# One packing transfer for the keys, batch 0's maxima ahead of pass 0, batch 1's products inside it

## The chip, the cores and the metric

The kernel runs on the 8 cores of one Trainium2 chip (two dies, cores 0 to 3 and 4 to 7). Every core executes the same program on four of the 32 batches; nothing is exchanged between cores. The metric is the device time in microseconds (us) of the slowest core, as a median over runs. A difference of less than 0.5%, some 2.6 us, can't be told from no change by a measurement of this kernel.

## What is computed

Two layers, each of a gated cross-attention to a long context and a gated feed-forward block:

```python
x = x + tanh(g_xattn[0]) * xattn_L0(layernorm(x), ctx, ctx)   # 16 heads of 8, 100 queries, 1444 keys
x = x + tanh(g_ffn[0])   * expert_attention(layernorm(x))     # 16 experts, gated, causal attention
x = x + tanh(g_xattn[1]) * xattn_L1(layernorm(x), ctx)
x = x + tanh(g_ffn[1])   * swiglu_moe(layernorm(x))           # router, top 2 of 8 experts, and a shared one

def xattn(q_in, ctx):          # per batch and head
    q, k, v = q_in @ Wq + bq, ctx @ Wk + bk, ctx @ Wv + bv
    return softmax(q @ k.T * 8 ** -0.5) @ v @ Wo + bo
```

x is (32, 100, 128), ctx is (32, 1444, 96), all float32.

## The kernel before, in words

A **pass** is the cross-attention of one batch in one layer: 8 passes, 0 to 7, on each core. A pass has 48 **units** (12 tiles of keys by 4 groups of four heads). For each unit PE multiplies packed queries and keys (`scores`, two matmuls, L1060), ACT takes the exponential (`probs`, L645), and PE multiplies by the values (`o_ps`, L1074).

Queries and keys are each split into three bf16 parts. The six useful products of parts lie in 96 rows (`Qp`, `Kp`: 48 + 32 + 16 rows), and three more rows carry minus the maximum of each query's scores, so that the exponential needs no further subtraction. That maximum is found ahead of the pass: PE forms 39 full products per batch (`slot<-k_r,Qm`, L980; 13 tiles of queries and heads by 3 thirds of the keys), ACT takes the rectified difference of two thirds (`over`, L625), and DVE takes the maxima (`mx`, L740 and L744). A transpose (T) and `shifts` (L758 to L762) turn them into the rows `mT`, which go through memory (`mscr`, L485) into `Qp` (L487).

The program is written in **steps** -2 to 8, and each engine's order is fixed by hand. In step s the units of pass s run, and between them the preparation of later batches: for batch s+2 the keys (K), the queries (X, Q) and the first 12 products (N, `EARLY = 12`); for batch s+1 the other 27 products (M), the values (V) and T. The tables `OTHERS`, `K_SPLIT_AT` and the like name the unit at which each piece stands. Steps -2 and -1 have no units of their own. All pieces share 4 PSUM banks, `slot`, in turn; PE fills a bank only when its reader four pieces earlier is done, and everything behind such a wait on PE, scores too, waits with it.

The keys of a batch go this way:

- PE forms them (L969), ACT moves them to `k32` (L580), DVE rounds them to `k_r` and to the first bf16 part (`high_keys`, L727, L724, L728), POOL makes the two other parts (`split_keys`, L517 to L522).
- SP writes the parts to memory (`write_keys`, `kscr`, L468); semaphore `k_out`.
- SP waits for `k_out` and packs them into `Kp` (`pack`, L462).
- The next batch's `high_keys` overwrites the first part, so its first cast waits for `k_out`. On DVE everything behind that cast waits too.

All transfers are issued by SP, in one queue, in the order in which its program stands: in a step first `pack` of the coming batch, then `shift_rows` of it, then `write_queries` and `write_keys` of the batch after it, then `prefetch` of the last stage's weights (steps 6 and 7). A wait of SP holds everything behind it.

After pass 7 the mixture of experts runs for the four batches at once, with weights that arrive in step 6 and are split into two parts during pass 7 (L666, from unit 10 on).

Of the kernel before, what the change touches and what calls it, by code (L numbers as in the profile page):

```python
# [97 lines left out]
SECOND_LATER, SOONER = 16, 38  # L98
# [7 lines left out]
XS_PARTS = 4  # L106
QM_PARTS = 4
# [23 lines left out]
USERS = _slot_users()  # L131
# [174 lines left out]
def pipeline(nc, env, ap, moe_w):  # L306
# [13 lines left out]
    with st:  # L320
# [58 lines left out]
        PACKS = 16 * 2 * PARTS  # L379
# [66 lines left out]
        with nc.Block() as block:  # L446
            @block.sync
            def _(sp):
                def pack(j):
# [9 lines left out]
                    sp.wait_ge(k_out, 16 * (j + 1))  # L459
                    for r, count in PARTS_AT:  # L460
                        src = kscr[nb, 0:count, :, 0:NK].rearrange("t (r g) n -> (t r) g n", g=PAIRS)
                        sp.dma_start(Kp[r:r + count * 2 * HD, nb, :, :], src).then_inc(pack_in[nb], 16)  # L462

                def write_keys(j):
# [3 lines left out]
                    sp.dma_start(kscr[j % 2, :, :, 0:NK].rearrange("t p n -> p t n"), ks[:]).then_inc(k_out, 16)  # L468
# [962 lines left out]
```

## Time and profile before

| | us |
|---|---|
| median of 3 runs | 522.94 (522.11 to 524.72) |
| the profiled execution | 521.49 |
| its span, first to last instruction of the slowest core (core 6) | 519.7 |
| spans of the other cores | 511.0 to 517.4 |
| start to the first score of pass 0 | 59.27 |
| pass 0, pass 1 | 44.8, 47.5 |
| passes 2, 3, 4 | 54.7 each |
| passes 5, 6, 7 | 49.5, 37.7, 32.8 |
| mixture of experts, to the end | 83.4 |

The profile is of one execution, and its rows are those of core 6. A pass runs from its first exponential to the next pass's; the last tiles of keys have 82 rows instead of 128, so the first 128-row `probs` after 82-row ones marks the start of a pass. PE is busy for 443.6 us (85%), DVE for 332.4, ACT for 303.3, POOL for 155.3.

### The profile page before, as it was taken

What the parts mean: (1) busy time and instruction counts of PE and PEld (TensorE: products, weight loads), DVE (VectorE), ACT (ScalarE), POOL (GpSimd) and SP (SyncE); (2) the same over time, 40 slices, a digit from 0 to 9 for tenths busy, and PEclk for the clock granted to TensorE, in tenths of its full rate; (3) what the DMA queues carried; (4) which work ended last, traced back from release to release, by engine and by line L of the source; (5) the groups of instructions that cost most, each with busy time, mean ns of one, the idle gap of its engine ahead of it and who ended that gap; (6) DMA issues with size and microseconds to landing.
All of it is one profiled execution on the core that took longest, in us unless ns stands there. A gap on an engine that the chain in (4) does not pass through costs nothing. (4 is left out here: it accounts for less than half of the span.)

```text
span 519.7 us, 13808 instructions; the slowest of 8 cores (511.0 to 519.7 us)
## 1 busy us (share of the span) xinstructions
PE 443.6 (85%) x5222; PEld 326.9 (63%) x5222; DVE 332.4 (64%) x980; ACT 303.3 (58%) x692; POOL 155.3 (30%) x151
## 2 busy tenths in 40 slices
PE   1795688998899899989898989999979696699996
PEld 0352466766686666767676767677656454577874
DVE  3888576767854887377738683778744303695663
ACT  0352465885765686458646765678758485463331
POOL 1635461233322523070506050422000040143510
PEclk9996587997999998999899989999989878599999
DMA  9848674177049104750276007900782940000000
GB/s 185 252 111 156 109 127 80 34 141 118 3 110 160 22 3 84 119 90 3 51 136 105 3 7 155 131 2 26 146 123 69 317 122 1 1 1 1 1 0 18
DMA packets 19008, 43.15 MB, mean 83 GB/s; under 512 B 4823, under 2 KB 5879, under 8 KB 18815
## 3 DMA queue, kind: packets, MB, share of 16 engines
q1 hardware_dynamic: 18943, 42.27, 40.9%
q8 instruction: 43, 0.70, 0.6%
q14 instruction: 22, 0.18, 0.1%
HBM read 32.04 MB, written 10.08 MB: 81 GB/s over the span
## 5 line engine op out<-in xcount | busy, mean ns | idle before, releaser
L645 ACT ACTIVATE probs<-scores 128x400 f32<-128x400 f32 (+1 forms) x384 | 177.4, 507 | 83.0 <-PE scores L1060 81.8
L980 PE MATMUL slot<-k_r,Qm 128*128 128x480 f32 (+1 forms) x312 | 142.5, 495 | 13.6 <-DVE mx L744 3.8
L1060 PE MATMUL scores<-Qp,Kp 99*128 99x200 bf16 (+1 forms) x768 | 125.9, 263 | 9.1 <-ACT probs L645 5.2
L740 DVE TENSOR_REDUCE mx<-slot 128x1 f32<-128x484 f32 x104 | 68.4, 658 | 74.6 <-PE slot L980 74.3
L1060 PEld LDWEIGHTS scores<-Qp,Kp 99*128 99x128 bf16 (+1 forms) x768 | 61.0, 106 | 56.8 <-issue 26.5
L1074 PE MATMUL o_ps<-probs,V 128*9 128x100 f32 (+1 forms) x3072 | 91.1, 264 | 0.0
L980 PEld LDWEIGHTS slot<-k_r,Qm 128*128 128x128 f32 x312 | 62.5, 208 | 25.8 <-DVE mx L744 9.6
L1074 PEld LDWEIGHTS o_ps<-probs,V 128*9 128x9 f32 (+1 forms) x3072 | 66.0, 95 | 20.0 <-ACT probs L645 8.4
L625 ACT ACTIVATE over<-slot 128x480 f32<-128x480 f32 x104 | 60.1, 578 | 19.0 <-PE slot L980 18.5
L744 DVE CUSTOM_DVE_ANT_0 over<-slot,over 128x480 f32<-128x480 f32 x104 | 67.8, 651 | 4.7 <-PE slot L980 4.2
L517 POOL TENSOR_TENSOR key_space<-key_space 128x480 f32<-128x480 f32 (+1 forms) x24 | 27.3, 1138 | 111.3 <-DVE key_space L728 111.3
L533 POOL TENSOR_TENSOR Qm<-q,columns 128x400 fp32r<-128x400 f32 x32 | 26.9, 868 | 110.8 <-DVE q L771 110.8
L969 PE MATMUL slot<-ctx,wkv 96*128 96x480 f32 (+1 forms) x48 | 26.2, 634 | 11.5 <-PEq L404 11.5
L974 PE MATMUL slot<-wkv,ctx 96*128 96x128 f32 (+1 forms) x192 | 31.8, 291 | 2.5 <-DVE mx L740 2.5
L1224 ACT ACTIVATE silu<-clip 128x400 f32<-128x400 f32 x33 | 17.7, 536 | 26.0 <-DVE clip L1271 25.8
L974 PEld LDWEIGHTS slot<-wkv,ctx 96*128 96x128 f32 (+1 forms) x192 | 29.1, 199 | 5.1 <-DVE mx L740 3.3
L587 ACT ACTIVATE V<-slot 128x256 f32<-128x256 f32 (+1 forms) x48 | 18.8, 392 | 18.5 <-PE slot L974 18.5
L522 POOL TENSOR_TENSOR key_space<-key_space 128x480 bf16<-128x480 f32 (+1 forms) x24 | 28.1, 1169 | 1.9
L519 POOL TENSOR_TENSOR key_space<-key_space 128x480 bf16<-128x480 f32 (+1 forms) x24 | 27.2, 1133 | 0.0
L1189 PE MATMUL y_ps<-hT,key_space 128*128 128x400 f32 x64 | 27.0, 508 | 0.0
L1284 DVE TENSOR_TENSOR hT<-silu,up_ps 128x400 f32<-128x400 f32 x29 | 16.5, 569 | 10.6 <-PE up_ps L1105 10.6
L580 ACT ACTIVATE key_space<-slot,columns 128x480 f32<-128x480 f32 (+1 forms) x24 | 15.8, 662 | 12.7 <-PE slot L969 12.6
(236 smaller groups left out, 604.4 us busy)
## 6 DMA issues: line engine op xcount, KB each, us to landing
kscr<-key_space SPq DMA_DIRECT2D x8, 1083.0 KB, 8.2
Kp<-kscr SPq DMA_DIRECT2D x8, 1083.0 KB
Kp<-kscr SPq DMA_DIRECT2D x8, 722.0 KB
expert_space<-in_f_wgu SPq DMA_DIRECT2D x1, 4096.0 KB, 17.2
Kp<-kscr SPq DMA_DIRECT2D x8, 361.0 KB
ctx<-in_ctxT SPq DMA_DIRECT2D x4, 541.5 KB, 15.0
expert_space<-in_f_w SPq DMA_DIRECT2D x1, 2048.0 KB, 19.7
Qp<-qscr SPq DMA_DIRECT2D x8, 150.0 KB
```

What stands on the lines that cost most here:

```text
L517: nc.gpsimd.tensor_tensor(kr[:, third], k32[:, third], ks[:, 0, third], ALU.subtract).then_inc(k_res, 1)
L519: nc.gpsimd.tensor_tensor(ks[:, 1, third], k32[:, third], ks[:, 0, third], ALU.subtract).then_inc(k_res, 1)
L522: nc.gpsimd.tensor_tensor(ks[:, 2, third], kr[:, third], ks[:, 1, third], ALU.subtract).then_inc(k_split, 1)
L625: done = nc.scalar.activation(over[:, (MT * j + tile) % 2, :], src[:, 0:NPAIR], ACT.Relu)
L645: nc.scalar.activation(probs[0:w, n % NP_], scores[0:w, n % NE, 0:QW], ACT.Exp).then_inc(exped, 1)
L740: now_read(nc.vector.tensor_reduce(mx[:, 0, i:i + 1], src[:, 0:CUT[1]], AX.X, ALU.max), step, kind, n)
L744: now_read(nc.vector.tensor_tensor_reduce(more, src[:, 0:NPAIR], more, 1.0, -3.0e38, ALU.add, ALU.max, mx[:, 1, i:i + 1]), step, kind, n)
L974: last = nc.tensor.matmul(slot[0:KW[t], c:c + D], ctx_sb[:, j % B, KS[t]:KS[t] + KW[t]], wv_sb[:, j // B, :], start=True, stop=True)
L980: last = nc.tensor.matmul(slot[:, 0:CUT[part + 1] - CUT[part]], rounded(Qm[:, j % 2, cols(i // NTH, P)]), rounded(k_r[:, j % 2, CUT[part]: ...
L1060: last = nc.tensor.matmul(scores[0:KW[n], unit % NE, cols(a, 2 * NQ)], Kp[0:ROWS + SH, nb, g, KS[n]:KS[n] + KW[n]], Qp[0:ROWS + SH, nb, co ...
L1074: last = nc.tensor.matmul(o_ps[32 * a:32 * a + HD + 1, cols(q, NQ)], V[0:KW[n], j % 2, n, 4 * q + a, :], probs[0:KW[n], unit % NP_, cols(a ...
L1189: nc.tensor.matmul(y_ps[:, 0:TOK], sdn if e == E else wdn[:, e, c, :], hT[:, k % NB, :], start=(k == 0), stop=(k == NC - 1)).then_inc(down ...
```

## The change

It has five parts.

- **Keys' scratch.** `kscr` gets six row blocks instead of three, one for each block of 16 rows of `Kp`. `write_keys` issues three transfers (3, 2 and 1 blocks; 1083, 722 and 361 KB) where it issued one (1083 KB). `pack` reads all 96 rows with one transfer of 2166 KB where it issued three (1083, 722 and 361 KB).
- **Step -1.** M and T of batch 0 stand at half their former unit, so T comes at unit 19 instead of 38, ahead of batch 1's keys (21 to 26) and queries (28, 30); the queries' normalisation begins at unit 20 instead of 16.
- **Batch 1's products.** `early_of(1)` is 0: the 12 products of batch 1 that stood at the end of step -1 move into step 0, which then holds all 39 of that batch, between units 0 and 33.
- **Loads.** The first block no longer loads the expert weights `f0_w` (2 MB) nor the contexts of all batches: `f0_w` is loaded in step 1 (PE waits for it in step 2 instead of step 0), batch 3's context in step 0. The clearing of `qscr` is issued ahead of the contexts.
- **The last stage's weights.** `prefetch(6)` stands ahead of `shift_rows(7)`, and the 4 MB of `wgu` come as eight transfers; SP waits for the scores of units 12, 15, ... 33 of pass 6 ahead of each.

```diff
-SECOND_LATER, SOONER = 16, 38
+SECOND_LATER, SECOND_LNQ, SOONER = 16, 20, 38
+HIDDEN_AT = [12 + 3 * e for e in range(E)]
+def early_of(j):
+
+    return 0 if j == 1 else EARLY
...
+    if step == STEPS[1] and kind in "MT":
+        return at // 2
...
-    users = [(k, i, place(step, k, i, at)) for k, i, at in USERS if INDEX[k](step) is not None]
+    users = [(k, i, place(step, k, i, at)) for k, i, at in (USERS_ALL if coming(step) == 1 else USERS)
+             if INDEX[k](step) is not None and (k != "N" or i < early_of(prep(step)))]
...
-        PACKS = 16 * 2 * PARTS
+        PACKS = 16 * (PARTS + 1)
...
-                sp.dma_start(ctx_sb[:, 1, :], ap["ctxT"][cols(1, DC), :]).then_inc(ctx_in[1], 16)
-                sp.dma_start(env["f0_w"], ap["f0_w"]).then_inc(experts_in, 16)
-                for b in range(2, B):
-                    sp.dma_start(ctx_sb[:, b, :], ap["ctxT"][cols(b, DC), :]).then_inc(ctx_in[b], 16)
                 sp.wait_ge(init, 2)
                 sp.dma_start(qscr.rearrange("b t r c -> (b t r) c"), Qp[0:ROWS, 0, 0:MROWS]).then_inc(q_clear, 16)
+                for b in range(1, B - 1):
+                    sp.dma_start(ctx_sb[:, b, :], ap["ctxT"][cols(b, DC), :]).then_inc(ctx_in[b], 16)
...
-                    sp.wait_ge(k_out, 16 * (j + 1))
-                    for r, count in PARTS_AT:
-                        src = kscr[nb, 0:count, :, 0:NK].rearrange("t (r g) n -> (t r) g n", g=PAIRS)
-                        sp.dma_start(Kp[r:r + count * 2 * HD, nb, :, :], src).then_inc(pack_in[nb], 16)
+                    sp.wait_ge(k_out, 16 * PARTS * (j + 1))
+                    src = kscr[nb, :, :, 0:NK].rearrange("t (r g) n -> (t r) g n", g=PAIRS)
+                    sp.dma_start(Kp[0:ROWS, nb, :, :], src).then_inc(pack_in[nb], 16)
...
-                    sp.dma_start(kscr[j % 2, :, :, 0:NK].rearrange("t p n -> p t n"), ks[:]).then_inc(k_out, 16)
+                    for r, count in PARTS_AT:
+                        t = r // (2 * HD)
+                        dst = kscr[j % 2, t:t + count, :, 0:NK].rearrange("t p n -> p t n")
+                        sp.dma_start(dst, ks[:, 0:count]).then_inc(k_out, 16)
...
-                        for dst, src in ((env["sgu_raw"], sgu), (env["sdn"], sdn),
-                                         (env["wgu_raw"], wgu.rearrange("e d f -> d e f"))):
-                            sp.dma_start(dst, src).then_inc(raw_in, 16)
+                        sp.dma_start(env["sgu_raw"], sgu).then_inc(raw_in, 16)
+                        sp.dma_start(env["sdn"], sdn).then_inc(raw_in, 16)
+                        for e in range(E):
+                            sp.wait_ge(scored, UNITS * step + HIDDEN_AT[e])
+                            sp.dma_start(env["wgu_raw"][:, e, :], wgu[e]).then_inc(raw_in, 16)
...
+                    if step == 0:
+                        sp.dma_start(ctx_sb[:, B - 1, :], ap["ctxT"][cols(B - 1, DC), :]).then_inc(ctx_in[B - 1], 16)
+                    if step == 1:
+                        sp.dma_start(env["f0_w"], ap["f0_w"]).then_inc(experts_in, 16)
+                    if coming(step) is not None:
+                        if step < PASSES - 1:
+                            prefetch(step)
                         shift_rows(coming(step))
...
-                        dve.wait_ge(k_out, 16 * j)
+                        dve.wait_ge(k_out, 16 * PARTS * j)
```

Where it moves instructions is seen in two places. The first is DVE in step -1. Before, the last cast of batch 1's keys (first row), batch 1's query (`q`, `qs`) and batch 0's last two tiles of maxima are mixed, and `mmax` of batch 0 comes behind them all:

```order
L728 CAST key_space<-key_space 128x480
L744 ISA over,mx<-slot,over 128x480 [waits slot3_read,slot2_full]
L744 ISA mx 128x1
L771 TENSOR_SCALAR q<-slot,columns 128x100 [waits q_out,qm_ok,slot0_full]
L776 CAST qs<-q 128x100 [waits slot0_read]
L777 TENSOR_TENSOR qr<-q,qs 128x100 [waits chain]
L740 TENSOR_REDUCE mx<-slot 128x1 [waits slot1_full]
L778 CAST qs<-qr 128x100 [waits chain]
L779 TENSOR_TENSOR qs<-qr,qs 128x100 [waits chain]
L744 ISA over,mx<-slot,over 128x480 [waits slot3_read,slot2_full]
L744 ISA mx 128x1
L748 TENSOR_REDUCE mmax<-mx 128x13 [waits slot2_read]
```

In the changed kernel (its lines there stand 9 to 19 higher) `mmax` and `mT` of batch 0 come first; the query's normalisation and the casts of batch 1's keys, the first of which waits for `k_out` of batch 0, follow:

```order
L767 TENSOR_REDUCE mmax<-mx 128x13 [waits slot0_read]
L777 TENSOR_SCALAR mT<-slot 13x128 [waits slot3_full]
L778 SCALAR_TENSOR_TENSOR mr<-slot,mT 13x128 [waits chain]
L780 CAST mT<-mr 13x128 [waits slot3_read]
L781 TENSOR_TENSOR mT<-mr,mT 13x128 [waits chain]
L275 BN_STATS q_stat<-x_sb 100x6 [waits slot2_read]
L276 BN_AGGR q_mv<-q_stat 100x2 [waits chain]
L280 TENSOR_SCALAR q_var<-q_mv 100x1 [waits chain]
L261 TENSOR_SCALAR q_bits<-q_var 100x1 [waits chain]
L746 CAST k_r<-key_space 128x484 [waits k_out,slot0_read]
```

Batch 0's maxima moved ahead of the wait for `k_out`; the wait itself stays. The second place is DVE at the start of step 0 in the changed kernel, from the last part of batch 1's queries on: two tiles of batch 1's maxima, then the cast of batch 2's keys, which waits for `k_out` of batch 1:

```order
L798 TENSOR_TENSOR qs<-qr,qs 128x100 [waits chain]
L759 TENSOR_REDUCE mx<-slot 128x1 [waits slot1_full,m_ready]
L763 ISA over,mx<-slot,over 128x480 [waits slot0_read,slot2_full]
L763 ISA mx 128x1
L759 TENSOR_REDUCE mx<-slot 128x1 [waits slot0_full]
L763 ISA over,mx<-slot,over 128x480 [waits slot3_read,slot1_full]
L763 ISA mx 128x1
L746 CAST k_r<-key_space 128x484 [waits k_out,slot3_read]
```

Before, five tiles of that batch (four of them from the 12 products of step -1) and half of a sixth stood ahead of that cast. So of batch 1's 13 tiles 11 now lie behind it, where 7 and a half lay. On PE, before, the product of unit 10 was the first to need a bank that DVE frees behind that cast; now it is one of unit 8.

## Rows read from the trace of the kernel before

**Rows 1.** Windows by stage: start:end, length, busy us of each engine, clock, DMA share, GB/s.

```profile
0.00:59.27 59.27, 33.00 (x96) 18.72 (x97) 42.02 (x109) 17.12 (x34) 28.52 (x36) 0.86 0.72 160
59.27:104.10 44.83, 40.92 (x529) 29.24 (x529) 30.10 (x77) 31.47 (x71) 13.91 (x13) 0.84 0.52 95
403.00:436.30 33.30, 26.93 (x506) 18.21 (x502) 7.56 (x35) 23.34 (x56) 5.86 (x4) 0.85 0.53 169
```

**Rows 2.** Timeline of the start (start, length, engine); one row of transfer landings.

```profile
2.50 0.42 SPq L411 DMA_DIRECT2D wqo<-in_wqo  x1
wqo<-in_wqo SPq DMA_DIRECT2D x1, 256.0 KB, 5.4
4.92 1.85 SPq L417 DMA_DIRECT2D expert_space<-in_f_w  x1
6.82 3.59 SPq L419 DMA_DIRECT2D ctx<-in_ctxT  x2
11.40 0.29 DVE L266 BATCH_NORM_STATS2 q_stat<-x_sb 100x6 f32<-100x128 f32 x1 [6.93 <-PEq L404]
```

**Rows 3.** Timeline, batch 0's keys up to pass 0's first score.

```profile
30.21 1.10 POOL L522 TENSOR_TENSOR key_space<-key_space 128x480 bf16<-128x480 f32 x1
31.34 0.41 SPq L468 DMA_DIRECT2D kscr<-key_space  x1
39.41 3.05 SPq L462 DMA_DIRECT2D Kp<-kscr  x3
59.27 0.49 PE L1060 MATMUL scores<-Qp,Kp 99*128 99x200 bf16 x2 [3.47 <-DMA Qp<-mscr]
```

**Rows 4.** Timeline, batch 1's keys up to batch 2's cast in pass 0.

```profile
39.49 0.41 DVE L727 CAST k_r<-key_space 128x484 fp32r<-128x484 f32 x1 [2.18 <-DMA kscr<-key_space]
45.02 3.35 POOL L533 TENSOR_TENSOR Qm<-q,columns 128x400 fp32r<-128x400 f32 x4 [13.71 <-DVE q L771]
57.22 1.09 POOL L522 TENSOR_TENSOR key_space<-key_space 128x480 bf16<-128x480 f32 x1
59.20 0.61 SPq L468 DMA_DIRECT2D kscr<-key_space  x1
68.05 0.41 DVE L727 CAST k_r<-key_space 128x484 fp32r<-128x484 f32 x1 [3.72 <-DMA kscr<-key_space]
69.41 0.48 PE L980 MATMUL slot<-k_r,Qm 128*128 128x480 f32 x1 [1.47 <-DVE mx L744]
```

**Rows 5.** Windows of the start's transfers and of pass 0.

```profile
16.00:18.00 2.00, 1.77 (x4) 0.93 (x4) 1.80 (x6) 0.17 (x2) 0.51 (x1) 1.00 0.99 396
32.00:37.00 5.00, 4.28 (x22) 3.04 (x21) 4.76 (x20) 2.55 (x7) 0.00 (x0) 1.00 0.92 240
60.50:65.50 5.00, 5.00 (x20) 2.99 (x20) 1.99 (x4) 4.08 (x9) 0.00 (x0) 0.72 1.08 214
68.20:82.00 13.80, 10.31 (x115) 7.32 (x119) 13.59 (x33) 7.30 (x18) 10.56 (x9) 0.82 0.96 155
82.00:88.00 6.00, 6.00 (x75) 4.78 (x67) 2.56 (x11) 3.35 (x8) 0.00 (x0) 0.56 0.33 44
```

**Rows 6.** Groups by line, from the page: busy us, mean ns, idle before.

```profile
L980 PE MATMUL slot<-k_r,Qm 128*128 128x480 f32 (+1 forms) x312 | 142.5, 495 | 13.6 <-DVE mx L744 3.8
L740 DVE TENSOR_REDUCE mx<-slot 128x1 f32<-128x484 f32 x104 | 68.4, 658 | 74.6 <-PE slot L980 74.3
L744 DVE CUSTOM_DVE_ANT_0 over<-slot,over 128x480 f32<-128x480 f32 x104 | 67.8, 651 | 4.7 <-PE slot L980 4.2
```

**Rows 7.** Timeline, starts of pass 1 and, last two rows, of pass 2.

```profile
102.08 0.55 SPq L468 DMA_DIRECT2D kscr<-key_space  x1
104.63 0.50 ACT L645 ACTIVATE probs<-scores 128x400 f32<-128x400 f32 x1 [0.51 <-PE scores L1060]
110.71 0.41 DVE L727 CAST k_r<-key_space 128x484 fp32r<-128x484 f32 x1 [0.97 <-DMA kscr<-key_space]
155.55 1.91 SPq L462 DMA_DIRECT2D Kp<-kscr  x3
164.64 0.41 DVE L727 CAST k_r<-key_space 128x484 fp32r<-128x484 f32 x1
```

**Rows 8.** Timeline of pass 7; the last stage's load.

```profile
415.15 0.42 ACT L666 ACTIVATE k_r<-expert_space 128x256 fp32r<-128x256 f32 x1 [3.03 <-DMA expert_space<-in_f_wgu]
```

More of the change, by code:

```diff
@@ L106, with _slot_users @@
 XS_PARTS = 4
+HIDDEN_AT = [12 + 3 * e for e in range(E)]
 QM_PARTS = 4
 PACE = 2
-def _slot_users():
-    late = MAXES - EARLY
-    users = [(M_START + n * (M_END - M_START) // (late - 1), "M", EARLY + n) for n in range(late)]
+def early_of(j):
+    return 0 if j == 1 else EARLY
+def _slot_users(early=EARLY):
+    late = MAXES - early
+    users = [(M_START + n * (M_END - M_START) // (late - 1), "M", early + n) for n in range(late)]
     users += [(N_START + n * (UNITS - N_START) // EARLY, "N", n) for n in range(EARLY)]
@@ L129 @@
 WEIGHED_AT = [[u for u in range(UNITS) if _weighed_at(u) == s] for s in range(2 * UNITS)]
-USERS = _slot_users()
+USERS, USERS_ALL = _slot_users(), _slot_users(early_of(1))
 STEPS = range(-2, PASSES + 1)
@@ L181, in users_of @@
 def users_of(step):
-    users = [(k, i, place(step, k, i, at)) for k, i, at in USERS if INDEX[k](step) is not None]
+    users = [(k, i, place(step, k, i, at)) for k, i, at in (USERS_ALL if coming(step) == 1 else USERS)
+             if INDEX[k](step) is not None and (k != "N" or i < early_of(prep(step)))]
     return sorted(users, key=lambda u: u[2])
 def product_of(j, n):
-    return (j - 2, "N", n) if n < EARLY else (j - 1, "M", n)
+    return (j - 2, "N", n) if n < early_of(j) else (j - 1, "M", n)
 def users_at(step, s):
@@ L493, in prefetch @@
                         sp.wait_ge(space_free, 1)
-                        for dst, src in ((env["sgu_raw"], sgu), (env["sdn"], sdn),
-                                         (env["wgu_raw"], wgu.rearrange("e d f -> d e f"))):
-                            sp.dma_start(dst, src).then_inc(raw_in, 16)
+                        sp.dma_start(env["sgu_raw"], sgu).then_inc(raw_in, 16)
[3 more added lines that the diff above has]
+                            sp.dma_start(env["wgu_raw"][:, e, :], wgu[e]).then_inc(raw_in, 16)
                     if step == 7:
-                        sp.wait_ge(k_out, 16 * PASSES)
+                        sp.wait_ge(k_out, 16 * PARTS * PASSES)
                         sp.dma_start(env["wdn"], wdn.rearrange("e (a f) c -> f e a c", a=FC)).then_inc(wdn_in, 16)
@@ L507, in _ @@
                         write_keys(prep(step))
-                    prefetch(step)
+                    if step == PASSES - 1:
+                        prefetch(step)
             @block.gpsimd
@@ L662, in _ @@
                             if s == WEIGHTS_AT[0]:
-                                act.wait_ge(raw_in, 48)
+                                act.wait_ge(raw_in, 16 * (2 + E))
                                 act.wait_ge(m_ready, PASSES)
@@ L732, in maximum @@
                     j = INDEX[kind](step)
-                    if n == PLAIN and step > STEPS[0]:
-                        dve.wait_ge(m_ready, prep(step))
+                    if n == PLAIN and j >= 1:
+                        dve.wait_ge(m_ready, j)
                     if part == DIFF:
@@ L945, in _ @@
                             begin("weights", route_batch(step))
-                        if s == LNQ_AT and prep(step) is not None and step > STEPS[0]:
+                        if s == (SECOND_LNQ if step == STEPS[1] else LNQ_AT) and prep(step) is not None and step > STEPS[0]:
                             begin("queries", normalise_queries(step))
@@ L1083, in _ @@
                         nc.tensor.matmul(o_ps[:, 0:FE], ones, ssq[:], start=True, stop=True).then_inc(sim_sum, 1)
+                    if expert_batch(step) == 0:
+                        pe.wait_ge(experts_in, 16)
                     if step == 0:
-                        pe.wait_ge(experts_in, 16)
                         pe.wait_ge(ones_in, 16)
@@ L1369, in build @@
                 "wdn": key_space[:, 0:E * FC * D].rearrange("p (e a d) -> p e a d", e=E, a=FC)}
-        env["scr"] = (nc.dram_tensor("kscr", (2, 3, P, NK_ROW), BF16).ap(), nc.dram_tensor("qscr", (2, PARTS, 2 * HD, MROWS), BF16).ap(),
+        env["scr"] = (nc.dram_tensor("kscr", (2, PARTS * (PARTS + 1) // 2, P, NK_ROW), BF16).ap(), nc.dram_tensor("qscr", (2, PARTS, 2 * HD, MROWS), BF16).ap(),
                       nc.dram_tensor("mscr", (2, SH, MPAD), BF16).ap())
```

## The prediction

> **What bounds the kernel now.** I read the windows cut at the passes first [rows 1]: pass 0 begins at 59.27 us, and in the 44.83 us of it no engine but PE is near full (40.92 us, at a mean clock of 0.84). The change touches the start, pass 0 and pass 7, so I followed these in the timeline, asking of each late instruction what it had waited for.
>
> Three waits stand out. First, nothing is computed until 11.40, when DVE's first instruction is released by the end of the first block; SP is issuing two contexts until 10.41 there (6.82 + 3.59), though the last weight that the engines ask for, `wqo`, has landed at 2.50 + 5.4 = 7.9 [rows 2]. Second, batch 0's keys: POOL ends their split at 30.21 + 1.10 = 31.31, the scratch write is issued at 31.34, `pack` can follow at 39.41, and the first score comes at 59.27 [rows 3]. Third, and this decides the change, the scratch also holds DVE. The first cast of a batch waits until the previous batch's parts are written out: batch 1's cast starts at 39.49, right behind the landing, and batch 2's, in pass 0, at 68.05, after 3.72 us of idle DVE that the scratch write of batch 1 ended [rows 4]. PE, waiting for banks that DVE frees, stands still for 1.47 us of it.
>
> So a scratch write is on the path twice before pass 0 has run 10 units. The first lets batch 1's casts begin, from which come batch 1's query, POOL's spreading of it at 45.02 and POOL's split until 57.22 + 1.09 = 58.31; the second write is issued at 59.20 [rows 4].
>
> **The start: earlier by 3.5.** Without `f0_w` and the last context SP ends its block near 6 us (three transfers of 0.42 us behind 4.46), and the engines then wait for `wqo` at 7.9 instead of 11.40: 3.5 us, with 0 as the other bound should another landing hold them. POOL's split of batch 0 then ends at 31.31 - 3.5 = 27.8.
>
> **The scratch write: 4.5 us dearer each time.** It takes 8.07 us from issue to landing (31.34 to 39.41). What is added is 1083 KB in two more transfers. In the window of the write the queue moved 240 GB/s, and 214 in that of the next one [rows 5]; at 240 the addition takes 4.5 us. The bounds are 2.7 us, at the 396 GB/s that loads reach at 16 to 18, and 8.1 us if the added bytes cost a whole write again. I take 4.5, since the row is of the same transfer. Batch 0's scratch thus lands at 27.8 + 8.1 + 4.5 = 40.4, 1.0 later than now: the earlier start is spent.
>
> **The packing transfer and T: nothing.** `pack` reads the same 2166 KB in one transfer. From its issue to the first score it was 19.9 us (39.41 to 59.27). If one transfer is no quicker than three, pass 0 begins at 40.4 + 19.9 = 60.3, and if it is quicker, earlier. T of batch 0 is ready well before. Neither matters, because of the next step.
>
> **Batch 1's keys and pass 0: 8.8 us later.** Batch 1's casts begin at 40.5. From there to POOL's spreading it was 5.5 us (39.49 to 45.02), with maxima of batch 0 in between that are now gone; I take 5.0 (bounds 3.5 and 5.5), so 45.5. POOL needs 13.3 us from there (45.02 to 58.31): 58.8, about when SP issued the write before. The write landed 8.85 us after its issue (59.20 to 68.05); with 4.5 more it lands at 72.15. Batch 2's cast starts at 72.2 instead of 68.05: 4.1 us later. Pass 0, begun at 60.3 or before, has by then scored the units up to 8, since 9 units at 44.83 / 48 = 0.93 us are 8.4 us, and PE waits for a bank. The lead that T and the pack gain ends here.
>
> Behind the cast, 36.6 us led to the first exponential of pass 1 (68.05 to 104.63 [rows 7]). What the cast now has behind it besides is 3.5 tiles of maxima. DVE pays 0.658 + 0.651 = 1.31 us for one [rows 6], 4.6 us together. It counts in full where DVE is the busy one, and from 68.2 to 82 DVE is busy 13.59 of 13.8 us [rows 5]. PE's side is no dearer: 10 products at 0.495 us, waits included, are 5.0 [rows 6]. Below, 0, were it all hidden; above, 4.6 and two units that PE is behind (8 instead of 10), 1.9. I take 4.6. In step -1 these products filled a wait for the packed keys, so taking them out there gives nothing back. Pass 1 begins at 72.2 + 36.6 + 4.6 = 113.4, 8.8 us later.
>
> **Pass 1: 3.2 us.** Batch 2's scratch write is issued 2.55 us ahead of pass 1 and batch 3's cast starts 6.1 us into it, after 0.97 us of idle DVE [rows 7]. With 4.5 added DVE idles 5.5 us. In pass 0 3.72 us of it cost PE 1.47, so the banks cover 2.25; that leaves 3.2 us (bounds 0 and 5.5). From pass 2 on the cast comes 9.1 us behind the landing (155.55 to 164.64 [rows 7]), more than 4.5, and nothing is lost. `f0_w`, loaded in pass 1, is needed a pass later.
>
> **Pass 7: 3.0 us back.** ACT waits 3.03 us for `wgu` at 415.15 [rows 8]. Loaded in pass 6 it is there. The bounds are 0 and about 5, since PE's clock stands at a mean of 0.85 in that pass [rows 1] and a gap less may raise it. SP's new waits for scores hold `shift_rows(7)` and the load of `wdn` behind them; the last is for unit 33 of 48, about 12 us before the end of a pass of 37.7 us, and `wdn` is asked for after pass 7.
>
> **The sum.** 8.8 + 3.2 - 3.0 = +9.0 us. The profiled execution took 521.49 us, 1.79 above its span; it becomes 530.5. The median of the runs is 1.45 above it, so I predict **532.0 us**.
>
> **Rival 1: the writes run as fast as loads, and the kernel ends faster.** If 2166 KB go at 396 GB/s they take 5.5 us, 1.0 more than the 4.5 of now. Batch 0's scratch lands at 36.9, batch 1's casts start at 37.0, POOL ends at 55.3, the second write lands at 65.2 and batch 2's cast is 2.9 us earlier than now. With half of the 4.6 us hidden under PE pass 1 begins 0.6 us earlier; its DVE wait of 0.97 + 1.0 is within what the banks cover; pass 7 gives 3.0. Sum -3.6: 519.3 by median. It decides at a cast of about 68.7, where all gains are used up. For it: the queue also carried the queries' pack at 32 to 37. Against it: at 60.5 to 65.5 the queue was full (share 1.08) at only 214 GB/s. Chance 0.20.
>
> The Trainium skill's page "HBM Reference" (Specifications) gives each core about 358 GB/s while both cores of a pair stream. By it 2166 KB would take an estimated 6.1 us, near this rival. The trace disagrees for these writes, with 240 and 214 GB/s.
>
> **Rival 2: pass 7 is held instead of helped.** The eight loads, 4.3 MB or 18 us at 240 GB/s, lie in the queue ahead of batch 7's shifts. If they are still moving at the end of pass 6, because the scratch write and the pack of batch 7 come first, pass 7 starts some 2 us late and loses what ACT's wait gave: 9.0 + 3.0 + 2.0 = +14, 537 by median. For it: one queue in order, and the added 1083 KB. Against it: the 12 us left. Chance 0.14.
>
> **How the numbers follow.** The forecast has 0.66; alone it spans 525 to 538, from 2.7 us per write and the products half hidden to 6 us per write or a fall of PE's clock such as at 82 to 88, where 6.0 us ran at 0.56 [rows 5]. Rival 1 spreads from 515 to 523, so it holds most of the faster cases and half of the unchanged ones. The range of 518 to 538 takes in the forecast's span, the better part of rival 1 and half of rival 2. Faster by over 0.5% (2.6 us, about what a measurement can tell): 0.18; within it 0.10; slower 0.72.
>
> **What the changed profile would show.** DVE's and PE's first instructions near 8 us; batch 0's pack issued near 40; pass 0's first score between 53 and 60, soon followed by a PE gap of 9 us or more that ends with a cast released by `kscr`, near 72; a cast in pass 1 that waits 5 us; passes 2 to 5 as long as before; no wait of ACT for `wgu` in pass 7. I am wrong if the three writes land less than 10 us after their issue, if POOL's split of batch 1 ends before 56, or if pass 0 has no such gap.

## The result and the profile after

The changed kernel takes 532.93 us (median of 4 runs, 529.95 to 536.29), against 522.53 for the kernel before in the same job (520.35 to 524.72). The ratio of its runs to those of before is 1.0226, with a 95% interval of 1.0175 to 1.0277: 10.4 us slower, where 9.0 were forecast. The profiled execution took 529.95 us, its span 528.2 on core 7. A core's passes differ by 1 to 3 us from its neighbours', so comparisons are made on means over the eight cores, from each core's marks in the two traces. One profile further down, of the kernel with another buffer, is of a slow run in which one die was longer than the other, and only cores 4 to 7 of it are read. The means:

| us, mean of 8 cores | before | after | difference | forecast |
|---|---|---|---|---|
| PE's first instruction | 11.3 | 9.9 | -1.4 | -3.5 |
| batch 1's first cast | 39.2 | 42.4 | +3.2 | +1.0 |
| batch 2's first cast | 67.2 | 73.4 | +6.2 | +4.1 |
| that cast to pass 1 | 35.9 | 37.9 | +2.0 | +4.6 |
| pass 1 begins | 103.1 | 111.2 | +8.1 | +8.8 |
| length of pass 1 | 47.5 | 51.1 | +3.6 | +3.2 |
| passes 2 to 5 | 213.1 | 213.0 | 0 | 0 |
| passes 6 and 7 | 68.8 | 67.7 | -1.1 | -3.0 |
| mixture of experts | 82.7 | 81.4 | -1.3 | 0 |
| end | 515.1 | 524.5 | +9.4 | +9.0 |

The windows of the slowest core (start:end, length, busy us of each engine, clock, DMA share, GB/s) are the start, passes 0, 1, 6 and 7, and stand against [rows 1]:

```profile
0.00:59.45 59.45, 28.09 (x87) 15.49 (x88) 36.19 (x97) 15.11 (x30) 26.68 (x35) 0.88 0.59 134
59.45:112.24 52.79, 41.53 (x542) 28.36 (x541) 34.20 (x90) 33.85 (x76) 15.25 (x15) 0.87 0.50 112
112.24:164.96 52.72, 44.31 (x580) 31.65 (x579) 34.88 (x111) 33.53 (x78) 17.28 (x17) 0.87 0.57 140
378.60:415.70 37.10, 31.75 (x544) 22.40 (x543) 20.22 (x70) 27.29 (x68) 0.40 (x1) 0.98 0.82 235
415.70:446.70 31.00, 27.18 (x497) 18.37 (x498) 7.90 (x35) 23.16 (x55) 5.86 (x4) 0.80 0.25 70
```

Pass 0 begins about where it did (first score at 58.92 against 59.27 on the two slowest cores, 1.3 us earlier on the mean) and is 8 us longer there, 9.4 on the mean, though PE works only 0.61 us more in it (41.53 against 40.92): the rest is standing still.

The timeline of the start, to be read against [rows 2]. SP's last two contexts take 5.14 us to issue on the slowest core, and that still ends the first block there:

```profile
5.15 5.14 SPq L428 DMA_DIRECT2D ctx<-in_ctxT  x2
10.78 0.29 DVE L275 BATCH_NORM_STATS2 q_stat<-x_sb 100x6 f32<-100x128 f32 x1 [6.31 <-PEq L413]
10.85 2.75 PE L988 MATMUL slot<-ctx,wkv 96*128 96x484 f32 x3 [10.85 <-PEq L413]
```

So it is on three of the eight cores (0, 2 and 7), where the issue takes 5.1 to 5.8 us. On the other five it takes 1.3 to 2.5, and their engines wait for `wqo`, as core 1's do:

```profile
9.75 0.29 DVE L275 BATCH_NORM_STATS2 q_stat<-x_sb 100x6 f32<-100x128 f32 x1 [5.28 <-DMA wqo<-in_wqo]
```

The timeline of the two writes, against [rows 3, 4]. Batch 0's three writes take 12.3 us from the first issue to the pack (30.73 to 43.04; 8.07 before), batch 1's 13.0 us (61.32 to 74.36). In brackets is the idle time before an instruction, and what ended it:

```profile
30.73 2.01 SPq L477 DMA_DIRECT2D kscr<-key_space  x3
43.04 0.62 SPq L468 DMA_DIRECT2D Kp<-kscr  x1
43.12 0.41 DVE L746 CAST k_r<-key_space 128x484 fp32r<-128x484 f32 x1 [2.49 <-DMA kscr<-key_space]
58.92 0.49 PE L1079 MATMUL scores<-Qp,Kp 99*128 99x200 bf16 x2 [11.26 <-DMA Qp<-mscr]
60.20 1.09 POOL L541 TENSOR_TENSOR key_space<-key_space 128x480 bf16<-128x480 f32 x1
61.32 1.99 SPq L477 DMA_DIRECT2D kscr<-key_space  x3
74.36 0.60 SPq L468 DMA_DIRECT2D Kp<-kscr  x1
74.43 0.41 DVE L746 CAST k_r<-key_space 128x484 fp32r<-128x484 f32 x1 [10.47 <-DMA kscr<-key_space]
75.79 0.77 PE L999 MATMUL slot<-k_r,Qm 128*128 128x484 f32 x1 [8.29 <-DVE mx L759]
```

Batch 2's cast now waits 10.47 us (3.72 before) and PE, behind it, 8.29 (1.47). In pass 1 the same happens again, against [rows 7]: the write is issued 2.3 us ahead of the pass, the cast waits 5.82 us and PE 5.16:

```profile
109.93 2.13 SPq L477 DMA_DIRECT2D kscr<-key_space  x3
123.18 0.41 DVE L746 CAST k_r<-key_space 128x484 fp32r<-128x484 f32 x1 [5.82 <-DMA kscr<-key_space]
124.54 0.77 PE L999 MATMUL slot<-k_r,Qm 128*128 128x484 f32 x1 [5.16 <-DVE mx L763]
```

The timeline of passes 6 and 7, against [rows 8]: the write of batch 7's keys, their pack, the last of the eight loads, batch 7's maxima on their way through memory, the first score of pass 7, and ACT's first use of the loaded weights:

```profile
375.11 2.15 SPq L477 DMA_DIRECT2D kscr<-key_space  x3
387.78 0.63 SPq L468 DMA_DIRECT2D Kp<-kscr  x1
399.74 5.00 SPq L507 DMA_DIRECT2D expert_space<-in_f_wgu  x3
404.85 0.40 SPq L494 DMA_DIRECT2D mscr<-mT  x1
413.46 0.25 SPq L496 DMA_DIRECT2D Qp<-mscr  x1
415.16 1.60 PE L1079 MATMUL scores<-Qp,Kp 99*128 99x200 bf16 x8 [2.68 <-issue]
425.47 0.43 ACT L685 ACTIVATE k_r<-expert_space 128x256 fp32r<-128x256 f32 x1
```

ACT's wait of 3.03 us is gone. In its place the maxima, a few KB, need 8.61 us (from their issue at 404.85 to 413.46, when SP issues the transfer that waits for their landing) behind the loads, and pass 7's first score waits.

### The profile page after: what moved, and what is told of

Its sections match the earlier page's. It is cut to its first block and busy times, and to the rows that moved or that the text cites. A ratio compares the mean times of both kernels' runs of the same rounds, so it can differ in the third digit from the quotient of the medians.

```text
span 528.2 us, 13817 instructions; the slowest of 8 cores (519.5 to 528.2 us)
## 1 busy us (share of the span) xinstructions
PE 437.5 (83%) x5222; PEld 321.5 (61%) x5222; DVE 329.4 (62%) x980; ACT 303.1 (57%) x692; POOL 154.5 (29%) x151
## 5 line engine op out<-in xcount | busy, mean ns | idle before, releaser
L999 PE MATMUL slot<-k_r,Qm 128*128 128x480 f32 (+1 forms) x312 | 138.5, 481 | 19.6 <-DVE mx L759 9.1
L1079 PE MATMUL scores<-Qp,Kp 99*128 99x200 bf16 (+1 forms) x768 | 125.9, 262 | 17.5 <-DMA Qp<-mscr 11.3
L999 PEld LDWEIGHTS slot<-k_r,Qm 128*128 128x128 f32 x312 | 60.0, 201 | 30.0 <-DVE mx L759 12.6
L1093 PEld LDWEIGHTS o_ps<-probs,V 128*9 128x9 f32 (+1 forms) x3072 | 64.9, 94 | 20.6 <-ACT probs L664 8.5
L763 DVE CUSTOM_DVE_ANT_0 over<-slot,over 128x480 f32<-128x480 f32 x104 | 67.7, 651 | 3.2 <-PE slot L999 2.5
L988 PE MATMUL slot<-ctx,wkv 96*128 96x480 f32 (+1 forms) x48 | 27.5, 663 | 10.9 <-PEq L413 10.9
L993 PE MATMUL slot<-wkv,ctx 96*128 96x128 f32 (+1 forms) x192 | 29.3, 277 | 0.6 <-DVE mx L759 0.5
L993 PEld LDWEIGHTS slot<-wkv,ctx 96*128 96x128 f32 (+1 forms) x192 | 27.0, 186 | 3.1 <-issue 0.9
L606 ACT ACTIVATE V<-slot 128x256 f32<-128x256 f32 (+1 forms) x48 | 19.0, 396 | 15.4 <-PE slot L993 15.1
L1304 DVE TENSOR_TENSOR hT<-silu,up_ps 128x400 f32<-128x400 f32 x29 | 16.5, 569 | 9.5 <-PE up_ps L1125 6.6
## 6 DMA issues: line engine op xcount, KB each, us to landing
kscr<-key_space SPq DMA_DIRECT2D x8, 361.0 KB, 11.4
```

The costliest lines, as they stand in the source:

```text
L763: now_read(nc.vector.tensor_tensor_reduce(more, src[:, 0:NPAIR], more, 1.0, -3.0e38, ALU.add, ALU.max, mx[:, 1, i:i + 1]), step, kind, n)
L988: last = nc.tensor.matmul(slot[:, 0:CUT[i + 1] - CUT[i]], wk_sb[:, j // B, :], ctx_sb[:, j % B, CUT[i]:CUT[i + 1]], start=True, stop=True)
L993: last = nc.tensor.matmul(slot[0:KW[t], c:c + D], ctx_sb[:, j % B, KS[t]:KS[t] + KW[t]], wv_sb[:, j // B, :], start=True, stop=True)
L999: last = nc.tensor.matmul(slot[:, 0:CUT[part + 1] - CUT[part]], rounded(Qm[:, j % 2, cols(i // NTH, P)]), rounded(k_r[:, j % 2, CUT[part]: ...
L1079: last = nc.tensor.matmul(scores[0:KW[n], unit % NE, cols(a, 2 * NQ)], Kp[0:ROWS + SH, nb, g, KS[n]:KS[n] + KW[n]], Qp[0:ROWS + SH, nb, co ...
L1093: last = nc.tensor.matmul(o_ps[32 * a:32 * a + HD + 1, cols(q, NQ)], V[0:KW[n], j % 2, n, 4 * q + a, :], probs[0:KW[n], unit % NP_, cols(a ...
```

## The experiments

Twelve kernels ran in three jobs. Each job ran the kernel before on its own chip too (521.24, 520.76 and 523.13 us in the three), so ratios are compared, not times across jobs.

### Which part makes it slow

**The scratch alone undone.** The changed kernel with one write of three blocks and three packs:

```diff
-                    for r, count in PARTS_AT:
-                        t = r // (2 * HD)
-                        dst = kscr[j % 2, t:t + count, :, 0:NK].rearrange("t p n -> p t n")
-                        sp.dma_start(dst, ks[:, 0:count]).then_inc(k_out, 16)
+                    sp.dma_start(kscr[j % 2, :, :, 0:NK].rearrange("t p n -> p t n"), ks[:]).then_inc(k_out, 16)
...
+                    for r, count in PARTS_AT:
+                        src = kscr[nb, 0:count, :, 0:NK].rearrange("t (r g) n -> (t r) g n", g=PAIRS)
+                        sp.dma_start(Kp[r:r + count * 2 * HD, nb, :, :], src).then_inc(pack_in[nb], 16)
```

> The changed kernel with the keys' scratch as it was: three row blocks written by one transfer, packed by three; all else of the change stays. Theory (the waits for the scratch write are the loss): the write takes 8 to 9 us again instead of 12.3 and 13.0, so batch 1's cast starts near 38.7 (43.12 in the changed kernel), the second write lands near 65.7, batch 2's cast starts near 66 (74.43), pass 1 starts near 104 (112.24), and its own cast waits 1 to 2 us instead of 5.82, pass 1 takes 48 to 49. Time 532.9 - 8.3 - 4.0 = 520 to 521. Rival (batch 1's products in pass 0 are the loss): only the wait of pass 1 comes back, and pass 1 starts near 109: 526 to 528.

Measured: 516.90 us, ratio 0.990 (0.9858 to 0.9942). The timeline of the second wait:

```profile
57.00 0.40 SPq L475 DMA_DIRECT2D kscr<-key_space  x1
64.88 0.41 DVE L744 CAST k_r<-key_space 128x484 fp32r<-128x484 f32 x1 [4.90 <-DMA kscr<-key_space]
66.24 0.77 PE L997 MATMUL slot<-k_r,Qm 128*128 128x484 f32 x1 [2.73 <-DVE mx L757]
```

The write takes 7.8 us, pass 1 begins at 102.6 on the mean and takes 47.0. Without its first part the change is a gain of 1%, where hardly any gain (520 to 521 us) had been expected.

**The scratch alone done**, on the kernel before (the same diff with its signs turned):

> The kernel before with the scratch part of the change alone: six row blocks, three writes, one packing transfer. Theory (waits for the write): two writes, each 4.2 us longer, in a row: batch 2's cast moves from 68.05 to 76, pass 1 starts 7 us later, and pass 1's wait costs 4 more: 522.5 + 11 = 533 to 534, as slow as the whole change or slower. Rival (the products are the loss): half of it, 526 to 528.

Measured: 536.68 us, ratio 1.0261 (1.0199 to 1.0323), slower than the whole change in its own job. The first cast of batches 1 and 2 waits 8.9 and 14.1 us. The timeline of the second:

```profile
65.58 2.00 SPq L470 DMA_DIRECT2D kscr<-key_space  x3
81.04 0.41 DVE L729 CAST k_r<-key_space 128x484 fp32r<-128x484 f32 x1 [14.11 <-DMA kscr<-key_space]
82.40 0.77 PE L982 MATMUL slot<-k_r,Qm 128*128 128x480 f32 x1 [11.86 <-DVE mx L746]
```

On this chip the write takes 15.4 us, 2.4 more than in the first profile. Pass 1 begins at 114.9 on the mean (+11.8) and takes 53.7. The expectation had the direction right, but was too low on both. Passes 6 and 7, on the other hand, take only 65.0 us (68.8 before), pass 6 alone 34.1 (37.3), although ACT still waits for `wgu` in pass 7:

```profile
434.27 0.42 ACT L668 ACTIVATE k_r<-expert_space 128x256 fp32r<-128x256 f32 x1 [3.82 <-DMA expert_space<-in_f_wgu]
```

**Another buffer for batch 1's parts.** All bytes, writes and products stay; batch 1's cast no longer overwrites what batch 0's write reads, nor batch 2's cast what batch 1's does:

```diff
+    def ks_of(j):
+        return ks_other if j == 1 else ks
...
-                    if i == 0 and j >= 1:
-                        dve.wait_ge(k_out, 16 * PARTS * j)
+                    if i == 0 and j >= 2:
+                        dve.wait_ge(k_out, 16 * PARTS * (1 if j == 2 else j))
...
+        env["ks_other"] = expert_space[:, 0:parts32].bitcast(BF16)[:, 0:3 * NK].rearrange("p (t n) -> p t n", t=3)
```

> The changed kernel with another buffer for the three parts of batch 1's keys (in the expert weights' space, free until step 1): batch 1's cast does not wait for batch 0's scratch, and batch 2's not for batch 1's. The bytes, the three writes and the products stay. Theory (the wait, not the bytes): DVE's wait of 10.47 us and PE's gap of 8.29 in pass 0 go, batch 2's cast starts near 62 to 66, pass 1 starts near 104 to 105; the wait of 5.8 in pass 1 stays. Time 532.9 - 8 = 525. Rival A (the added bytes slow the queue for all): pass 1 starts no sooner than 110, 531. Rival B (products): DVE's work behind the cast takes its place, pass 1 starts near 108: 528 to 529.

Measured: 524.98 us, ratio 1.0067 (1.0028 to 1.0107). The timeline of core 4:

```profile
59.53 2.20 SPq L482 DMA_DIRECT2D kscr<-expert_space  x3
67.07 0.41 DVE L751 CAST k_r<-key_space 128x484 fp32r<-128x484 f32 x1 [1.79 <-ACT key_space L604]
74.44 0.60 SPq L473 DMA_DIRECT2D Kp<-kscr  x1
```

The write is as long as ever, 14.9 us, and nobody waits for it: batch 2's cast starts 7.4 us ahead of the landing. On cores 4 to 7 pass 1 begins at 102.8 on the mean and takes 51.8, so the wait in pass 1 is still paid. It is the wait and not the bytes, and not the products either, which are all in pass 0 here.

**Batch 1's products back in step -1** (`early_of` returns `EARLY` for every batch):

```diff
-    return 0 if j == 1 else EARLY
+    return EARLY
```

> The changed kernel with batch 1's first 12 products back at the end of step -1. The forecast's price of 4.6 us for them: 532.9 - 4.6 = 528.3. Theory from the trace of the changed kernel (37.8 us from batch 2's cast to pass 1 against 36.6 before, so that they cost 1.2): 531.7, not to be told from the changed kernel; batch 2's cast stays near 74.4. Rival: the products stand in PE's program ahead of pass 0 and its gap of 11.3 us ahead of pass 0's first score hides them, but their maxima stand ahead of batch 2's cast, and 534.

Measured: 533.35 us, ratio 1.0207 (1.0161 to 1.0252): nothing to be told from the changed kernel. From batch 2's cast to pass 1 it is now 34.2 us on the mean instead of 37.9, but the cast comes at 75.6 instead of 73.4. The writes were slower in this job, so this pair alone doesn't settle a price; it is taken up below.

### When the write is issued

**The keys' parts written ahead of the shift**, on the changed kernel with all its bytes:

```diff
+                        if step >= 0 and prep(step) is not None:
+                            write_keys(prep(step))
                         shift_rows(coming(step))
                     if prep(step) is not None:
                         write_queries(prep(step))
-                        write_keys(prep(step))
+                        if step < 0:
+                            write_keys(prep(step))
```

> The changed kernel, but from step 0 on SP writes the keys' parts of the batch after next ahead of the shift of the coming batch's maxima, so that the write is issued when POOL has split them (near unit 20) and not at the end of the pass. Theory (the wait of pass 1 is the write, issued late): batch 3's cast in pass 1 waits for nothing, PE's gap of 5.16 us there goes, pass 1 takes 47 to 48 us instead of 49 to 52.7; the wait of 10.47 us in pass 0 stays. Time 532.9 - 4 = 528 to 529. Rival (the queue is full in pass 0 and the pack of batch 1 is pushed back, so pass 1 starts later): 533. If the forecast's 3.2 us for this wait were right: 529.7.

Measured: 519.49 us, ratio 0.9979 (0.9961 to 0.9996). The order of two calls takes the whole loss away, three times what I expected. The timeline:

```profile
89.28 2.04 SPq L477 DMA_DIRECT2D kscr<-key_space  x3
120.15 0.41 DVE L749 CAST k_r<-key_space 128x484 fp32r<-128x484 f32 x1
373.86 1.08 SPq L468 DMA_DIRECT2D Kp<-kscr  x1
399.39 0.35 SPq L494 DMA_DIRECT2D mscr<-mT  x1
404.48 0.25 SPq L496 DMA_DIRECT2D Qp<-mscr  x1
```

Batch 2's write is issued at 89.28 in mid pass 0, and batch 3's cast waits for nothing; pass 1 takes 46.1 us on the mean (51.1 in the changed kernel). The half that I had not foreseen lies in pass 6. Batch 7's parts are written long before, so that its pack is issued 0.25 us after the pass begins at 373.61 and not 9.2 us after (378.60 to 387.78 above). The maxima still need 5.1 us, but the queue is through with the loads in time for pass 7, and passes 6 and 7 take 62.3 us instead of 67.7. Pass 0's wait stays, with pass 1 beginning at 112.9.

**The loads sooner**, on the kernel with the scratch as it was:

```diff
-HIDDEN_AT = [12 + 3 * e for e in range(E)]
+HIDDEN_AT = [2 + 2 * e for e in range(E)]
```

> The changed kernel with the scratch as it was (516.9 us by itself), and the eight loads of the last stage's weights issued at units 2, 4, ... 16 of pass 6 instead of 12, 15, ... 33. Theory (the rows of batch 7's maxima wait in the queue behind the loads: 5 to 8 us from issue to landing against 1.3 before): the transfer lands 1.3 to 2 us after its issue, pass 7 starts without the gap of 1.7 us or more, and passes 6 and 7 take 64 to 65 us together instead of 65.5 to 69.5 (mean 66.9): 514.5 to 515.5. Rival (the hold costs nothing, since pass 7's start is set by DVE or the clock): 517.

Measured: 516.79 us, ratio 0.9927 (0.9901 to 0.9954): nothing gained, and my theory missed. The timeline of the maxima:

```profile
392.90 0.34 SPq L492 DMA_DIRECT2D mscr<-mT  x1
398.71 0.25 SPq L494 DMA_DIRECT2D Qp<-mscr  x1
```

They still need 5.8 us. The last load was issued at 379.31 instead of 393.63 and landed 31.0 us behind the issue of batch 7's pack (367.47 to 398.49), against 30.7 without the edit (369.57 to 400.26). What ends the loads is the queue, which has the pack ahead of them, and not when they are issued.

**The loads alone**, on the kernel before:

```diff
-                        for dst, src in ((env["sgu_raw"], sgu), (env["sdn"], sdn),
-                                         (env["wgu_raw"], wgu.rearrange("e d f -> d e f"))):
-                            sp.dma_start(dst, src).then_inc(raw_in, 16)
+                        sp.dma_start(env["sgu_raw"], sgu).then_inc(raw_in, 16)
+                        sp.dma_start(env["sdn"], sdn).then_inc(raw_in, 16)
+                        for e in range(E):
+                            sp.wait_ge(scored, UNITS * step + HIDDEN_AT[e])
+                            sp.dma_start(env["wgu_raw"][:, e, :], wgu[e]).then_inc(raw_in, 16)
...
+                        if step < PASSES - 1:
+                            prefetch(step)
                         shift_rows(coming(step))
```

> The kernel before with the last part of the change alone: eight loads of the last stage's weights in pass 6, ahead of batch 7's shift. Forecast: ACT's wait of 3.03 us goes, 522.5 - 3.0 = 519.5 (518 against a before of 520.8). Forecast's second rival (the shift is held behind the loads): pass 7 starts 2 us late and nothing is gained, 522.5 (521). Theory from the traces (the queue drains some 31 us after the pack of batch 7 is issued, with 1 to 2 us left over for pass 7's start): passes 6 and 7 take 66 to 68 us against 66 to 70.6, a gain of 1 us, 521.5 (520).

Measured: 519.47 us, ratio 0.9906 (0.9868 to 0.9944), 3.7 us less than its before. Passes 6 and 7 take 67.0 us (68.8), the mixture of experts 81.6 (82.7): 2.9 together. ACT finds the weights there:

```profile
399.82 0.67 SPq L486 DMA_DIRECT2D mscr<-mT  x1
404.10 0.25 SPq L488 DMA_DIRECT2D Qp<-mscr  x1
415.91 0.43 ACT L672 ACTIVATE k_r<-expert_space 128x256 fp32r<-128x256 f32 x1
```

The maxima need 4.3 us here, just in time. So on the old schedule the two gains come to the forecast's 3.0, 1.1 of it in the mixture, where the forecast had none, and not to the 1 us that I expected.

### The start, and what is best

**The contexts behind the first block**, on the kernel with the scratch as it was:

```diff
                 sp.dma_start(qscr.rearrange("b t r c -> (b t r) c"), Qp[0:ROWS, 0, 0:MROWS]).then_inc(q_clear, 16)
-                for b in range(1, B - 1):
-                    sp.dma_start(ctx_sb[:, b, :], ap["ctxT"][cols(b, DC), :]).then_inc(ctx_in[b], 16)
...
+                for b in range(1, B - 1):
+                    sp.dma_start(ctx_sb[:, b, :], ap["ctxT"][cols(b, DC), :]).then_inc(ctx_in[b], 16)
                 for step in STEPS:
```

> The changed kernel with the scratch as it was (516.9 us), and the contexts of batches 1 and 2 issued behind the first block instead of at its end. Forecast's theory (SP's issue of contexts holds the end of the first block): PE's first instruction comes near 8 us on all cores (8.2 to 11.4 in the changed kernel, mean 9.9), pass 0 starts 1.5 to 2 us earlier, and so does batch 2's cast: 515. Rival (the block's end is held by something else, such as the clearing of the queries' scratch that waits for DVE's and POOL's first work): first instruction at 9 to 11 as now, 517.

Measured: 514.69 us, ratio 0.9873 (0.9844 to 0.9902), 2.1 us below the kernel with sooner loads in the same job. The timeline of the start:

```profile
5.58 0.88 SPq L509 DMA_DIRECT2D ctx<-in_ctxT  x2
9.25 0.29 DVE L275 BATCH_NORM_STATS2 q_stat<-x_sb 100x6 f32<-100x128 f32 x1 [4.78 <-DMA wqo<-in_wqo]
9.27 0.50 PEld L986 LDWEIGHTS slot<-ctx,wkv 96*128 96x128 f32 x2 [9.27 <-DMA wqo<-in_wqo]
```

The engines now wait for `wqo` on all cores, as the forecast had it, and begin at 7.8 to 9.5 on the eight cores (mean 8.7): on the core shown `wqo` itself lands later than the 7.9 of before.

**All together**: the scratch as it was, the other buffer, the keys first, the loads sooner, the contexts behind the block (the diffs above, in one kernel).

> All that the runs point to: the changed kernel with the scratch as it was, the other buffer for batch 1's keys, keys written ahead of the shift, loads sooner, contexts behind the first block; batch 1's products stay in pass 0. Theory: no cast of the first three batches waits for a write, pass 1 starts near 99 to 101 (103 with the scratch as it was), pass 1 takes 46 to 47, passes 6 and 7 64 to 65: 516.9 - 3 - 1 - 2 - 1 = 510. Rival (the work behind batch 2's cast, and not the cast's time, sets pass 1's start): pass 1 starts at 102, 513.

Measured: 515.71 us, ratio 0.9898 (0.9874 to 0.9922). Pass 1 begins at 99.8 on the mean, as expected; passes 6 and 7 take 68.0, not 64 to 65, and the time is neither the 510 expected nor the rival's 513.

**The keys first and the contexts behind the block**, with the scratch as it was:

> The changed kernel with the scratch as it was, the contexts behind the first block, and the keys' parts written ahead of the shift. What is open is why the order alone gave 13 us in the changed kernel where 4 were expected. Theory (the last write, of batch 7's parts, is issued at the end of step 5 and holds the pack of batch 7 and with it all loads of pass 6 by 12 to 14 us; with the order turned the queue is free by the end of pass 6): passes 6 and 7 take 61 to 64 us together here too (66 to 69 with the contexts behind the block alone), and the time is 514.7 - 4 = 510 to 511. Rival (the short write of three blocks never held them): 514 to 515.

Measured: 517.52 us, ratio 0.9889 (0.985 to 0.9928). The rival was right: passes 6 and 7 take 67.3 us, as without. What the order gave in the changed kernel's passes 6 and 7 it doesn't give with the short write and three packs.

**The same with batch 1's products back in step -1:**

> The same kernel with batch 1's first 12 products back at the end of step -1: their price by itself, on the same chip. Forecast's term: 4.6 us less from batch 2's cast to pass 1 (36.7 to 32), and 4.6 less in time: 506. Theory (the 4.6 us of maxima in pass 0 are DVE's work that has to be done either way; in step -1 they stand ahead of batch 2's cast, which then comes 2 us later): 33.8 us from the cast to pass 1, the cast 2 to 3 us later, 510 as without. Rival: they fill PE's gap of 12 us ahead of pass 0, and the whole is gained, 506.

Measured: 516.65 us, ratio 0.9865 (0.9828 to 0.9902). The cast comes at the same 64.5, and pass 1 begins at 99.8 instead of 101.5, 35.3 us behind it instead of 37.0 (32 by the forecast's term, 33.8 by my theory). So in pass 0 the products cost 1.7 us; in the time that can't be told from nothing.

**The same with the other buffer:**

> The same kernel as the first of this set with the other buffer for batch 1's keys besides. Theory: DVE's remaining wait of 3 to 4 us in pass 0 goes, batch 2's cast starts 1 to 2 us sooner, pass 0 takes 43 instead of 44.5: 509. Rival (seen in the kernel with all parts together, where the writes of batches 2 and 3 took 12 to 18 us): no gain, 510 to 511.

Measured: 517.68 us, ratio 0.9889 (0.9846 to 0.9933): pass 1 begins 1.7 us sooner (99.8) and passes 6 and 7 take 1.6 us longer (68.9). No gain.

## Why the prediction was right, and where it was not

**The scratch write** carries the result, as forecast. It was put at 4.5 us more per write and measured 4.2 for batch 0 (8.07 to 12.3) and 4.2 for batch 1 (8.85 to 13.0) on the slowest cores, and 4.7 for both on the mean (7.8 to 12.5 and 8.1 to 12.8); at 1024 bytes to the KB, the 240 GB/s of the working give 4.6. Undoing it alone gives all of the loss back and more; the other buffer gives back 8 us with every byte in place. None of the three signs against the forecast came: the writes took over 10 us, POOL's split ended at 61.3, and pass 0 has its gap behind the cast that `kscr` released, of 8.29 us up to 75.8 (9 or more up to about 72 had been forecast).

**The start missed.** The step "SP ends its block near 6 us" failed, on three cores. Of the three transfers at the end, two were priced at 0.42 us each from the small loads of [rows 2], though the 6.82 + 3.59 us of the contexts stood in the same group: they took 5.14 us. That holds on three cores, which begin at 10.8 to 11.4. On the other five the block ends in time, and it is the landing of `wqo` at 7.9 that was too early: they begin at 8.2 to 9.8, released by it. Instead of -3.5 the engines began 1.4 us earlier on the mean. With the contexts issued behind the block it is 2.6, since `wqo` then releases all eight, at 7.8 to 9.5; so the issue of the contexts made up about 1.2 of the missing 2.1, and the late `wqo` the rest.

**Batch 2's cast** came 2.1 us later than forecast (+6.2 against +4.1), which is the size of the start's miss, 3.5 - 1.4.

**The products were too dear.** The step "36.6 + 4.6" missed: the cast to pass 1 took 37.8 on the slowest core, not 41.2. With the products out of pass 0 and a cast that waits 10 us or more, it takes 33.8 on most cores (34.0 and 34.2 on the mean in the two kernels). So the products cost 37.9 - 34.2 = 3.7 behind a late cast, near the 4.6; but the 36.6 was not fixed. Measured without the long wait, the price is 1.7. Why the stretch without the products is shorter behind a late cast is not shown: PE had issued the same 22 score matmuls by then (on six cores before, on all eight in the two kernels), the two late casts go with one pack and the early ones with three, and with the products inside pass 0 the stretch is not shorter behind a late cast (37.9, against 37.0 with the scratch as it was). The two misses, 2.1 too early and 2.6 too dear, nearly cancel by luck, and pass 1 began 8.1 us later instead of 8.8.

**Pass 1**: DVE's wait was forecast at 5.5 and is 5.82 (5.5 on the mean). PE lost 5.16 there, not 3.2, since the banks covered only 0.66 of it and not 2.25; that the pass lost 3.6 on the mean, near the 3.2, is in part luck. Passes 2 to 5 are unchanged, as said.

**Pass 7**: the wait for `wgu` went, but the gain of 3.0 came only as 1.1, with 1.3 more in the mixture of experts, which was not forecast: all eleven other kernels with the loads in pass 6 show 81.3 to 81.6 there, the two without 82.2 and 82.7. And the 1.1 are not the loads' gain. With the scratch part alone, ACT's wait and all, passes 6 and 7 take 65.0 us; with the loads in pass 6 besides they take 67.7 here, and 70.9 in the kernel with the products back, which ran in the same job as the 65.0; what else differs between these kernels lies ahead of pass 2. So beside the one pack the step "Loaded in pass 6 it is there" bought no time in these passes but cost 2.7 to 5.9 us, and a gain of the scratch part in pass 6, which the forecast put at nothing, covered it: luck again. What ate the loads' gain is rival 2's mechanism, seen on all eight cores as a gap of 1.1 to 3.8 us ahead of pass 7. The 12 us that spoke against it were counted from the last issue; what counts is that the pack of batch 7, held until 387.78 by the longer write, stands ahead of the loads in the queue. The Trainium skill's "DMA: Bandwidth & Descriptors" (Queues, rings and completion order) says that a DMA engine takes up descriptors in the order of their ring. The trace agrees: the transfer that waits for the maxima was issued 0.16 us after the last load had landed (413.30 and 413.46).

**The pack in one transfer** was put at nothing, and this missed too, in its favour. From its issue to the first score it took 15.9 us (43.04 to 58.92) instead of 19.9, and on the mean 15.5 instead of 20.0; so pass 0 began no later although the pack was issued 3.6 us later. It is the scratch part that does it and not the earlier T: with that part alone it is 16.5, and with all parts but that one 20.4. And pass 6 loses a stall, below.

**Rival 1** needed the writes at 396 GB/s. While batch 1's were under way the queue moved this (windows of the changed kernel):

```profile
61.50:66.50 5.00, 5.00 (x37) 3.02 (x40) 1.51 (x5) 4.60 (x10) 0.00 (x0) 0.89 0.89 233
66.50:71.50 5.00, 1.00 (x38) 0.60 (x26) 0.00 (x0) 1.39 (x4) 0.00 (x0) 0.79 1.07 197
```

At 233 and 197 GB/s, with a share of 0.89 and 1.07, the queue came nowhere near it.

## What to carry over

A buffer that a transfer still reads is a lock on the engine that refills it: a cheaper read that makes the write longer is paid by whoever waits for the write, so ask first when the write is issued and who overwrites its source. Here the whole change costs 2.3% with the write behind a shift in the queue's program and nothing with the write ahead of it. A load moved forward in the same queue can be paid for by what then stands behind it: one wait of ACT went, and a wait for a few KB came. And a stretch measured behind an early event must not be added whole to a late one: without the products it was 35.3 and 35.9 us behind early casts, 34.0 and 34.2 behind late ones, and with them 37.0 and 37.9.

## What the runs showed of the hardware

**In pass 6 PE stalls beside three packing transfers and hardly beside one.** In the kernel before PE stands 3.00 us in mid pass 6, for nothing that the profile shows, while the three packs move at 154 GB/s; no load has been issued yet. With the scratch part alone the one pack moves at 230 GB/s at that point of the pass, with no load issued either, and PE is busy throughout. The row and the window of the kernel before, and the window of the scratch part alone:

```profile
383.88 0.93 PE L980 MATMUL slot<-k_r,Qm 128*128 128x484 f32 x2 [3.00 <-issue]
378.00:383.00 5.00, 2.88 (x50) 2.24 (x38) 2.59 (x12) 3.30 (x8) 0.00 (x0) 1.00 1.03 154
401.00:406.00 5.00, 5.00 (x67) 3.94 (x65) 3.37 (x12) 4.38 (x12) 0.00 (x0) 1.00 1.05 230
```

The largest such gap between 8 and 28 us into pass 6 is 1.8 to 3.4 us on the eight cores of the kernel before and 1.2 to 5.5 in seven others with three packs (the kernel with all together has 0.9 to 2.1). It is at most 1.2 in the changed kernel, at most 1.5 in three of the four others with one pack, and up to 2.1 in the fourth. So the scratch part takes the stall away. Three packs by themselves are not enough for it: in passes 2 to 5 of the kernel before they move too, and PE has no gap over 0.8 us in that stretch. Whether it is the one pack or its blocks that helps, which no run separates, and by what path the transfers reach PE, is open.

**A write's price differs between jobs**: the first two of a core took 11.7 to 14.6 us in the changed kernel's profile, and 12.2 to 16.2 in the three kernels with the same writes of the first job of experiments. That goes with the scratch alone costing 13.6 us there by its ratio, and not 11.

The kernel with the contexts behind the block is 1.3% faster than the one before. The parts that the runs favour and that no kernel here joined are one pack, the keys' parts first, the other buffer and the contexts behind the block; that was not run.
